# Layer 1 experts: where block 0 is loaded, where the second plan stands, and when results are turned back

### What does this kernel compute?

```python
logits = einsum('bsd,de->bse', x, Wg); P = softmax(logits)
mask = one_hot(top_k(P, 2)).sum(-2)
P_norm = P * mask / ((P * mask).sum(-1) + 1e-9)
h = gelu(einsum('bsd,edf->ebsf', x, W1) + b1)      # F = 512
y_e = einsum('ebsf,efd->ebsd', h, W2) + b2
y = einsum('ebsd,bse->bsd', y_e, P_norm)
```

### Which lines change?

Block 0's buffers (`first_rows`, `first_w`) and the semaphores of the rings now live for the whole kernel. At the start they also hold scratch of layer 0. The attention's SyncE program loads block 0's weights once the first plan is made, and its rows once the attention's scattered rows have landed. TensorE turns block 0 ahead of the last tokens' own transposes and projection, and VectorE splits it first. The GELU table is loaded at the phase's start. `back(n - 2)` and `scale(n - 2)` move from the end of a step to behind `up(n)` and ahead of `turn(n + 1)` and `split(n + 1)`. `dve_have` moves from step 4 to the end of step 3, and `dve_plan` from step 5 to step 4. The logits go to `p_x`, so `turn(3)` waits for the step that reads them.

```diff
@@ phase_attention, sync
                 sp.wait_ge(s_packed, 16 * (E + 2))
+                sp.wait_ge(s_chosen, count(DVE_CHOICES, B - 1, "plan"))
+                load_weights(sp, plan, packed, 0, first_w, s_w[0])
+                sp.wait_ge(s_sent, POOL_SENDS[B])
+                load_rows(sp, plan, rows, 0, first_rows[:], s_rows[0])
@@ phase_experts1, sync
-                weights(0)
                 sp.wait_ge(s_rest, POOL_SENDS[B])
-                for n in range(EARLY):
+                for n in range(1, EARLY):
+                    weights(n)
                     token_rows(n)
-                    if n + 1 < EARLY:
-                        weights(n + 1)
@@ scalar
+                k.load_table(ACT.Gelu)
@@ tensor
+                turn(0)
                 pe_turn(k, p_t, lambda t: C[:, tile0 + t, :], GT).then_inc(s_piece, 1)
                 pe.wait_ge(s_taken, count(ACT_TAKES, B, "turn"))
                 pe_project(k, p_y[0], r).then_inc(s_piece, 1)
-                turn(0)
                 for n in range(NB + 2):
                     if n < NB:
                         up(n)
                     if n == 2:
                         pe.wait_ge(s_taken, count(ACT_TAKES, B, "features"))
-                        pe_logits(k, p_t, r, w_gate).then_inc(s_piece, 1)
+                        pe_logits(k, p_x, r, w_gate).then_inc(s_piece, 1)
+                    if n >= 2:
+                        back(n - 2)
                     if n + 1 < NB:
+                        if n == 2:
+                            pe.wait_ge(s_chosen, count(DVE_CHOICES, B, "shift"))
                         if n == 4:
                             pe.wait_ge(s_chosen, count(DVE_CHOICES, B, "counts"))
                         turn(n + 1)
...
-                    if n == 2:
-                        pe.wait_ge(s_chosen, count(DVE_CHOICES, B, "shift"))
...
-                    if n >= 2:
-                        back(n - 2)
@@ vector
+                split(0)
                 dve.wait_ge(s_piece, count(PE_PIECES, B, "project"))
...
-                split(0)
                 for n in range(NB + 2):
                     if n < NB:
                         low(n, 0)
...
+                    if n >= 2:
+                        scale(n - 2)
                     if n + 1 < NB:
                         split(n + 1)
+                    if n == 4:
+                        dve_plan(k, chain, z, EARLY, NB - EARLY).then_inc(s_chosen, 1)
                     if n < NB:
                         for f in range(1, FC):
                             low(n, f)
...
                         dve_locate(k, dve, chain, r, s_chosen)
-                    if n == 4:
                         dve_have(k, chain, z, r.rank[0:1, GT, :], False)
-                    if n == 5:
-                        dve_plan(k, chain, z, EARLY, NB - EARLY).then_inc(s_chosen, 1)
-                    if n >= 2:
-                        scale(n - 2)
```

More of the change, by code:

```diff
@@ L238, in bound_gates, with phase_start @@
     nc.vector.scalar_tensor_tensor(out=row, in0=sign[:], scalar=-1.0, in1=size[:], op0=ALU.add, op1=ALU.mult).then_inc(done, 1)
-def phase_start(k, Q, Vs, V, rows, s_pads, WT, column, x, w_rows, loads0, splits0):
+def phase_start(k, Q, Vs, V, rows, s_pads, WT, column, x, w_rows, first_rows, loads0, splits0):
     nc, ins = k.nc, k.ins
@@ L272, in phase_start @@
         tiny, w_gate = tmp("tiny", [P, GT * 2 * H]), tmp("w_gate", [P, E])
-        scr = {n: tmp(f"g0_{n}", [P, T, E]) for n in ("p", "cand")}
-        scr |= {"masks": tmp("g0_masks", [P, 2, T, E]), "values": tmp("g0_values", [P, 2, T]), "r": tmp("g0_r", [P, T])}
+        space = first_rows[:].rearrange("p t w -> p (t w)")
+        scr = {n: space[:, i * T * E:(i + 1) * T * E].rearrange("p (t e) -> p t e", e=E) for i, n in enumerate(("p", "cand"))}
+        scr |= {"masks": space[:, 2 * T * E:4 * T * E].rearrange("p (i t e) -> p i t e", i=2, t=T), "values": tmp("g0_values", [P, 2, T]), "r": tmp("g0_r", [P, T])}
         wts, parts, own = tmp("wts", [P, T, E]), tmp("parts", [P, T, 2 * E]), tmp("own", [2 * E, E])
@@ L1177 @@
 DVE_CHOICES += [(n, B - 2) for n in ("residual", "spread", "shift", "pick")]
-DVE_CHOICES += [("residual", B - 1), ("spread", B - 1), ("index", B - 2)] + [(n, B - 1) for n in ("shift", "pick", "index")]
+DVE_CHOICES += [("residual", B - 1), ("spread", B - 1), ("index", B - 2)] + [(n, B - 1) for n in ("shift", "pick", "index", "plan")]
 DVE_CHOICES += [(n, B) for n in ("residual", "spread", "shift", "pick", "counts", "index", "plan")]
@@ L1383, in pe_ranks, with phase_attention @@
     return nc.tensor.matmul(dst[:, 0:(n + 1) * E], k.all_one[:], earlier, start=False, stop=True, skip_group_check=True)
-def phase_attention(k, V, C, part, dram, bufs, s_store, s_begin, s_slot, packed, rows, s_pads, before, route_w, signals, taken, plan, parcel, half_index):
+def phase_attention(k, V, C, part, dram, bufs, s_store, s_begin, s_slot, packed, rows, s_pads, before, route_w, signals, taken, plan, parcel, half_index, block0):
     nc = k.nc
@@ L1397, in phase_attention @@
     s_piece, s_taken, s_chosen, s_scaled, s_sent = signals
+    first_rows, first_w, s_rows, s_w = block0
     s_dve, s_pool = k.sems("ar", "dve pool")
@@ L1876, in _ @@
                         dve_have(k, chain_r, z, first.rank[0:1, GT, :], True)
-                        dve_plan(k, chain_r, z, 0, EARLY)
+                        dve_plan(k, chain_r, z, 0, EARLY).then_inc(s_chosen, 1)
                     if u == LAST + 6:
@@ L1891, in _, with load_rows, load_weights, phase_experts1 @@
                 normalise(HALVES - 1)
-def phase_experts1(k, C, rows, packed, results, plan, taken, before, route_w, signals):
+def load_rows(eng, plan, rows, n, dst, sem):
+    row0 = eng.value_load(plan[0:1, 0, n:n + 1], min_val=0, max_val=TRASH)
+    eng.dma_start(dst.rearrange("p t w -> p (t w)"), rows[ds(row0, GN), :].rearrange("(p t) w -> p (t w)", t=GT)).then_inc(sem, 16)
+def load_weights(eng, plan, packed, n, dst, sem):
+    e = eng.value_load(plan[0:1, 1, n:n + 1], min_val=0, max_val=E - 1)
+    eng.dma_start(dst[:, 0:WUSED].bitcast(F32), packed[ds(e, 1), :, 0:WUSED].rearrange("o p w -> p (o w)")).then_inc(sem, 16)
+def phase_experts1(k, C, rows, packed, results, plan, taken, before, route_w, signals, block0):
     nc = k.nc
     s_piece, s_taken, s_chosen, s_norm, s_rest = signals
-    s_rows, s_w = k.sems("x1_rows", "0 1 2 3 4"), k.sems("x1_w", "0 1 2 3")
+    first_rows, first_w, s_rows, s_w = block0
     s_xT, s_x, s_up, s_gelu, s_low, s_y, s_yT, s_back, s_scaled, s_idx, s_sum, s_res = k.sems(
@@ L1912, in tmp @@
             return ph.enter_context(nc.sbuf_tensor(name, shape, dt))
-        got = tmp("got", [P, ROW_RING, GT, RW])
-        w = tmp("w_ring", [P, WT_RING, WP], F32R)
+        got_ring = tmp("got", [P, ROW_RING - 1, GT, RW])
+        w_ring = tmp("w_ring", [P, WT_RING - 1, WP], F32R)
         x = tmp("x1_parts", [P, 2, GN], F32R)
@@ L1926, in phase_experts1, with got, w @@
         p_x, p_t = psum(nc, ph, "p_x2", 1)[0], psum(nc, ph, "p_t1", 1)[0]
+        def got(n):
+            return got_ring[:, n % ROW_RING - 1] if n % ROW_RING else first_rows[:]
+        def w(n):
+            return w_ring[:, n % WT_RING - 1] if n % WT_RING else first_w[:]
         def bring(eng, b, c):
@@ L1944, in up_weights @@
             at = part * F1 + f * P
-            return w[:, n % WT_RING, at:at + P]
+            return w(n)[:, at:at + P]
         def down_weights(n, part, f):
             at = HID + part * F1 + f * D
-            return w[:, n % WT_RING, at:at + D]
+            return w(n)[:, at:at + D]
         def up_bias(n, f):
             at = 2 * HID + f
-            return w[:, n % WT_RING, at:at + 1].bitcast(F32)
+            return w(n)[:, at:at + 1].bitcast(F32)
         def down_bias(n):
             at = 2 * HID + FC
-            return w[:, n % WT_RING, at:at + 1].bitcast(F32)
+            return w(n)[:, at:at + 1].bitcast(F32)
         with nc.Block() as block:
@@ L1962, in token_rows @@
                 def token_rows(n):
-                    row0 = sp.value_load(plan[0:1, 0, n:n + 1], min_val=0, max_val=TRASH)
                     wait_pos(sp, s_scaled, n - ROW_RING + 1)
                     wait_pos(sp, s_idx, n - ROW_RING + 1)
-                    sp.dma_start(got[:, n % ROW_RING].rearrange("p t w -> p (t w)"),
-                                 rows[ds(row0, GN), :].rearrange("(p t) w -> p (t w)", t=GT)).then_inc(s_rows[n % ROW_RING], 16)
+                    load_rows(sp, plan, rows, n, got(n), s_rows[n % ROW_RING])
                 def weights(n):
-                    e = sp.value_load(plan[0:1, 1, n:n + 1], min_val=0, max_val=E - 1)
                     wait_pos(sp, s_yT, n - WT_RING + 1)
-                    sp.dma_start(w[:, n % WT_RING, 0:WUSED].bitcast(F32), packed[ds(e, 1), :, 0:WUSED].rearrange("o p w -> p (o w)")).then_inc(s_w[n % WT_RING], 16)
-                weights(0)
+                    load_weights(sp, plan, packed, n, w(n), s_w[n % WT_RING])
```

(29 more changed lines are left out.)

### What does the profiler show before the change?

One profiled execution on the slowest core, in us unless ns is written; L12 is line 12 of the kernel. 1 busy time (PEld: TensorE's weight loads), 2 busy tenths in 40 slices (PEclk: granted clock), 3 DMA queues, 4 the chain that ended last, 5 costly groups with the idle time before them and its releaser, 6 DMA issues. The chain is left out here.

```text
span 1297.3 us, 23569 instructions
## 1 busy us (share of the span) xinstructions
PE 1098.5 (85%) x8620; PEld 554.9 (43%) x8620; DVE 1030.0 (79%) x1667; ACT 903.3 (70%) x1659; POOL 470.6 (36%) x640
## 2 busy tenths in 40 slices
PE   5775999996669999999989989899999896979990
PEld 3544677774313333232323333223323233758870
DVE  5785677765989999989889998989899862857763
ACT  5664544446429888888878978788888684858870
POOL 1221455556301323214124022152024174376662
PEclk9996999997759999999989999999999897989995
DMA  8992000000841332311002000111000015568845
GB/s 298 408 408 117 1 1 0 0 1 9 300 162 39 103 124 74 118 40 27 26 10 84 26 26 2 50 63 46 12 2 2 1 68 190 199 231 283 274 148 194
DMA packets 51100, 135.19 MB, mean 104 GB/s; under 512 B 9818, under 2 KB 16242, under 8 KB 46896
## 3 DMA queue, kind: packets, MB, share of 16 engines
q1 hardware_dynamic: 31648, 74.88, 16.8%
q10 hardware_dynamic: 13328, 46.15, 9.1%
q0 software_dynamic: 6016, 12.74, 2.8%
HBM read 62.94 MB, written 72.25 MB: 104 GB/s over the span
## 5 line engine op out<-in xcount | busy, mean ns | idle before, releaser
L1799 DVE TENSOR_REDUCE halfmax<-p_m 128x2 f32<-128x1024 f32 x512 | 600.3, 1219 | 46.1 <-PE p_m L1637 41.7
L1784 ACT ACTIVATE prob<-p_s 128x512 f32<-128x512 f32 x1024 | 552.5, 595 | 118.2 <-PE p_s L1653 96.2
L1664 PE MATMUL p_out<-prob,Vs 128*32 128x256 f32 x4096 | 335.6, 400 | 24.3 <-ACT xn L1748 16.1
L1637 PE MATMUL p_m<-K,Q 48*128 48x512 bf16 x1024 | 209.7, 407 | 42.0 <-DVE halfmax L1799 32.0
L1653 PE MATMUL p_s<-Q,K 51*128 51x512 bf16 x1024 | 212.1, 389 | 1.0 <-DMA Q<-mrows 0.7
L1664 PEld LDWEIGHTS p_out<-prob,Vs 128*32 128x32 f32 x4096 | 82.3, 109 | 203.6 <-issue 118.3
L1637 PEld LDWEIGHTS p_m<-K,Q 48*128 48x128 bf16 x1024 | 49.8, 93 | 244.2 <-issue 134.8
L917 POOL TENSOR_TENSOR mid_parts<-hT,mid_parts 128x512 fp32r<-128x512 f32 x64 | 84.0, 1313 | 97.7 <-ACT mid_parts L840 97.6
L2100 POOL DMA_INDIRECT results<-scaled,index x92 | 95.0, 1032 | 41.8 <-issue 23.8
L1653 PEld LDWEIGHTS p_s<-Q,K 51*128 51x128 bf16 x1024 | 84.8, 95 | 39.9 <-ACT prob L1784 19.1
L1506 POOL TENSOR_TENSOR mparts<-top,ones 128x16 bf16<-128x16 f32 x32 | 7.7, 241 | 242.3 <-DVE top L1805 222.1
(11 more groups left out here) (428 smaller groups left out, 1768.6 us busy)
## 6 DMA issues: line engine op xcount, KB each, us to landing
slot_rows<-fill ACTq DMA_DIRECT2D x1, 33800.0 KB, 89.8
w_ring<-packed_weights SPq DMA_DIRECT2D x23, 1026.5 KB, 5.2
got<-slot_rows SPq DMA_DIRECT2D x23, 520.0 KB, 6.0
packed_weights<-parcel SPq DMA_DIRECT2D x8, 1024.0 KB, 5.0
Q<-q_parts SPq DMA_DIRECT2D x64, 96.0 KB
K<-k_parts SPq DMA_DIRECT2D x64, 96.0 KB
parcel<-in_L_ffn_W SPq DMA_DIRECT2D x16, 256.0 KB, 5.3
X<-in_L_attn_x ACTq DMA_DIRECT2D x4, 512.0 KB, 5.7
```

The lines of the kernel that those rows point to most:

```text
L1637: last = nc.tensor.matmul(pair_of(("top", u, n))[:, par * GN:(par + 1) * GN], Q[rows_of, q, pair, at:at + P], K[rows_of, q, pair, kh * GN: ...
L1664: last = nc.tensor.matmul(p_out[32 * h:32 * h + 32, part * HQ:(part + 1) * HQ], Vs[:, quad(u) % 2, kt, h, :], prob[:, kt % 2, h, part * HQ ...
L1784: nc.scalar.activation(prob[:, kt % 2, h, :], score_tile(4 * kt + h)[:, :], ACT.Exp).then_inc(s_exp, 1)
L1799: nc.vector.tensor_reduce(halfmax[:, u % 2, n, :], pair_of(("top", u, n))[:, :].rearrange("p (a s) -> p a s", a=2), AX_X, ALU.max).then_in ...
```

### How fast was the old version?

| | us |
|---|---|
| median of 3 runs | 1303.02 (1300.93 to 1303.48) |
| profiled execution, its own time | 1299.13 |
| its span in the trace | 1297.3 |
| TensorE busy, 1087 to 1095 | 3.16 of 8, granted clock 0.50 |
| TensorE busy, 1135 to 1151 | 7.24 of 16, granted clock 0.81 |
| TensorE busy, 1151 to 1258 | 106.97 of 107, granted clock 0.98 |
| TensorE busy, 1258 to 1297.3 | 5.61, granted clock 0.63 |
| ScalarE's table load ahead of the first GELU, at 1099.45 | 1.28 |
| projection of the last 512 tokens on TensorE, at 1089.18 | 2.08 |
| second plan on VectorE, from 1139.43 to 1142.74 | 3.3 |

### What was predicted before the run?

TensorE was taken to bound the experts' phase from 1151 to 1258 us. Gains of about 8.2 us through block 7 (the start's 2.5 included) and 2.8 at the end sum to 11: 1303 - 11 = 1292 us, range 1287 to 1298.

### Faster or slower?

About level: a run takes 0.36% less time than it did.

| | before | changed |
|---|---|---|
| median, us | 1300.93 (7 runs, 1297.59 to 1304.02) | 1297.76 (7 runs, 1292.66 to 1302.26) |
| ratio | 1 | 0.9964, 95% interval 0.9947 to 0.9981 |
| profiled execution, its own time | 1299.13 | 1302.14 |
| its span | 1297.3 | 1300.3 |
| attention's end in it | 1085.19 | 1088.77 |

The account below looks back on a forecast made before the run.

Parts of the forecast that it names:

- Block 0 earlier: Start of the experts' phase: block 0's products start near 1095.5 instead of 1097.73; gain about 2.5 us.
- The end of the kernel: GpSimd's train of the last 12 scatters starts earlier, with results turned back about 3 us earlier; gain about 2.8 us.
- Block 7: Block 7's rows land earlier, turn starts near 1145.2, 5.8 us earlier; gain up to here about 8.2, the start's 2.5 included.
- the clock kept: At block 7 the clock should not fall, saving 0.7 us on the turn and about 1.3 on the products.
- one `back` hidden: At block 7, `back(4)` moved ahead adds 0.4 us of gain.
- the strongest way to a slower kernel: `scale` ahead of `split` on VectorE waits, holding TensorE up 0.8 us in each of 16 blocks: 1308 us; slower 0.04.

### Why was the prediction right in its direction, and its gain more than twice too large?

The forecast was 1292 us, a gain of 11; the ratio of 0.9964 is a gain of 4.7 us (2.5 to 6.9). That the median of 1297.76 lies just inside the range of 1287 to 1298 is partly luck: the kernel before measured 1300.93 beside it, 2.1 us less than the 1303.02 that the forecast started from, and the measured ratio makes 1298.3 of 1303.02. The forecast's sum had three terms.

**Block 0 earlier: 2.5 forecast, 2.6 measured.** The first product came 12.54 us behind the attention's end before and 9.94 in the changed kernel. With block 0's early loading, turn and split undone alone, block 0's products came 2.1 us later than in the changed kernel, block 7's 2.9 and block 22's 3.6, so in the traces the gain reaches the end. The ratio was then 0.9983 (0.9963 to 1.0004), which overlaps the changed kernel's 0.9947 to 0.9981. The intermediate dates were off: the attention's last scatter, forecast to land some 3 us behind its issue, took 5.28 us with block 0's weights being loaded beside it, and the row load behind it 3.12 us where 3.5 were forecast.

**The end of the kernel: 2.8 forecast, 2.9 measured.** From block 22's first product to the end of the last issued result there were 23.24 us before and 20.37 after; with `back` and `scale` put back to the end of a step it was 23.25 again.

**Block 7: this is the step that failed.** It was to bring 5.7 us beyond the start's gain: the turn 5.8 us earlier in all, the clock kept (2.0), one `back` hidden (0.4). Measured in the changed kernel's trace, block 7's first product came 0.8 us earlier in all, and its 12 products ended 1.6 us later than before.

The main cause that the runs show is the order on VectorE, where an operation that waits for a result buffer now stands ahead of the one that feeds TensorE. `scale(4)`, which weighs block 4's result, now stands ahead of `split(7)`, which makes the parts that block 7's products read. It needs one of 4 result buffers, and the first block's results could be issued only behind the routing's 8 scatters, from 1145.14 on; the last of those four was issued from 1149.24 and landed 7.96 us later, at 1157.2. VectorE stood idle for 10.44 us, TensorE 3.70 us ahead of block 7's products, and then ran those 12 in 5.42 instead of 3.04 us, since the granted clock had fallen to 0.50. With 5 buffers instead of 4 the split of block 7 waited for its turn alone, the products came 3.9 us earlier (1.1 of it from ahead of the turn) and ran in 2.96 us, and the ratio went to 0.9939; with 3 buffers they came 6.9 us later and it went to 1.0007. By time alone only the kernel with 3 buffers is clear of the changed one, as the intervals of those with 4 and 5 overlap. The forecast had named this wait as the strongest way to a slower kernel, priced as 0.8 us in each of 16 blocks, and had put it at nothing in its sum. It falls on one block, and there it is large: after it GpSimd, with four scatters of 1.29 us (5.2 us) in a block of about 6.4 us, catches up.

With five buffers the gain was 8 us of the 11 (0.9939). For the other 3 no run was made, but they are of the size of two smaller errors that stay with five buffers: block 7's turn came 5.1 us earlier than before, where 5.8 had been forecast, and the clock, on which the sum counted for 2.0, fell behind the wait ahead of that turn.

The wait for the buffer also hides what the earlier plan brings. With the plan put back a step alone, block 7's turn came 3.5 us later than in the changed kernel, its products at the same distance (70.78 against 70.59), and the ratio was 0.9968, hardly other than 0.9964.

The two smaller errors of the same step, in the changed kernel, are these. The turn came 4.0 us earlier, not 5.8: the routing's first scatter had a lead of 0.7 instead of 2.5, and the train of 8 scatters took 12.6 us instead of 10.4, because one of them took 3.32. Of the missing lead, some 0.9 is this trace's own: block 0's 12 products took 5.04 us in it and 3.80 to 4.12 in the five other traces with the early loading, where that lead was 1.5 to 2.1. The reordered steps may take the rest: with block 0's part undone the scatter came 1.75 later than before, of which 1.1 is again block 0's products (5.44 us, 4.34 before). Which of the steps delays it was not separated. The rows' load was issued 2.3 us behind the train's end, where the forecast's dates make 3.4, and took 3.5 us to the turn, 4.5 forecast; together that gave back 2. And the clock was not kept: the wait ahead of the turn was 3.5 us where 2 had been forecast, and behind it the granted clock stood at its lower level, 0.50 (1.2 of 2.4 GHz), for part of `down(5)` in the changed kernel and for nearly all of it with five buffers, as behind the wait of 8.78 us before:

```profile
1151.03 1.11 PE L2036 MATMUL p_x<-ident,got 128*128 128x128 f32 x4 [8.78 <-DMA got<-slot_rows]
```

The stretches of the changed kernel and of the one with five buffers (us, busy time and count of TensorE, its weight load, VectorE, ScalarE and GpSimd, granted clock, DMA share, GB/s), the changed one first:

```profile
1149.00:1152.00 3.00, 1.36 (x6) 1.26 (x7) 0.00 (x0) 0.52 (x1) 2.15 (x3) 0.82 0.94 303
1152.00:1155.00 3.00, 3.00 (x9) 2.32 (x9) 0.00 (x0) 0.00 (x0) 2.39 (x3) 0.61 0.89 316
1155.00:1158.00 3.00, 0.66 (x3) 0.19 (x1) 0.78 (x3) 0.69 (x1) 2.35 (x3) 0.96 0.57 217
1158.00:1161.00 3.00, 1.64 (x4) 1.36 (x5) 2.97 (x5) 0.00 (x0) 2.19 (x2) 0.50 0.94 293
1161.00:1164.00 3.00, 3.00 (x9) 2.33 (x8) 0.95 (x3) 2.82 (x5) 2.33 (x3) 0.50 0.88 343
1164.00:1167.00 3.00, 3.00 (x17) 2.48 (x17) 1.71 (x3) 2.08 (x4) 2.39 (x3) 0.91 0.17 53
```

```profile
1149.00:1152.00 3.00, 3.00 (x10) 2.52 (x11) 1.91 (x4) 0.00 (x0) 2.39 (x3) 0.50 0.85 248
1152.00:1155.00 3.00, 3.00 (x9) 2.38 (x8) 1.27 (x3) 0.00 (x0) 2.39 (x3) 0.55 0.82 321
1155.00:1158.00 3.00, 3.00 (x16) 2.41 (x16) 0.83 (x2) 2.83 (x5) 2.39 (x3) 1.00 0.43 126
```

With five buffers TensorE pays for one dip of the clock (0.50 and 0.55), with four for two (0.61, then 0.50).

The trace of the changed kernel shows the span behind the attention's end only 0.6 us shorter, the timed runs 4.7 (2.5 to 6.9). One trace stands for one execution, and this one's time lies near the top of its kernel's range; the same wait stood in a second trace, that of the kernel with block 0's part undone (4.36 us on TensorE). How much the wait varies from run to run stays open, and with it whether the 6.6 us between the traces with four and five buffers, or the 3 us between their timed ratios, is the better size for it.

### What carries over to other kernels?

On an engine that works in order, an operation that waits for a ring's buffer should not be moved ahead of one that feeds the bottleneck, unless the ring's consumer is known to be ahead at that moment: look at the step where the consumer's queue is longest, not at the average one. When a wait is shortened, date every other input of the operation behind it, as the next wait may end only a few microseconds earlier. A gain that is worked out from a load's arrival should be followed to the first product that uses it.

### What did the runs show of the hardware?

The landing of a scatter took longer with loads in flight. In the changed kernel's chain the last scatter of results took 2.09 us to land, with nothing beside it, and the fourth one, from 1149.24, took 7.96 us, with a load of weights (1026 KB) issued at 1148.28 and one of rows (520 KB) at 1149.44. With the second plan a step later, the fourth scatter was issued from 1145.60, ahead of those loads (1146.67 and 1147.84), and had landed by 1147.88. The Trainium skill, "DMA: Bandwidth & Descriptors", section "Issuing engines are not separate DMA queues", says that DMAs of the sync and the gpsimd engine run on the same 16 DMA engines and interleave; the trace agrees, with a DMA share of 0.89 to 0.94 in the stretches from 1149 to 1155.

```profile
1278.56 2.09 DMA results<-scaled,index
```

VectorE and GpSimd seem to slow each other in places. In the changed kernel the four normalising operations of GpSimd, beside VectorE's subtractions, took 3.25 us (3.62 to 3.80 with 3 or 5 buffers, with the plan late and with `split` ahead of `scale`), where before, and with block 0's part undone, they took 1.74 and 1.75 beside a VectorE that was idle or read PSUM. And a copy of 128x4 elements on VectorE took 1.00 us beside GpSimd's multiplication, and 0.16 a block later beside GpSimd's scatters:

```profile
1104.36 3.25 POOL L1233 TENSOR_SCALAR rt_wide<-X,last_rstd,last_nmr 128x128 f32<-128x128 f32 x4
...
1125.17 1.42 POOL L1257 TENSOR_TENSOR rt_pay<-gate_row,last_values 128x512 f32<-128x512 f32 x1 [8.31 <-DVE before L1283]
```

```profile
1125.61 1.00 DVE L2160 CAST index<-got 128x4 uint32<-128x4 f32 x1
...
1133.91 0.16 DVE L2160 CAST index<-got 128x4 uint32<-128x4 f32 x1
```

The Trainium skill, "GPSIMD Engine Reference", section "1. Specifications", says that GpSimd shares its SBUF interfaces with VectorE and contends with VectorE's instructions that have two SBUF inputs; the first pair of numbers agrees, as those subtractions have two.

One of the routing's 8 scatters took 3.31 or 3.32 us in five of the six traces in which the plan stands in step 4 (the changed kernel, those with 3 and with 5 buffers, split ahead of scale, and block 0's part undone), and 1.63 us in the sixth, with `back` and `scale` late; in the kernel before and in the one with the later plan none took over 1.45. It began each time within 1.1 us of the plan's end on VectorE. What makes it long was not tried and stays open.
